# Mending the node rows that cross a partition: a gather and scatter in DRAM replaced by one-hot products in SBUF

## The diff under test

The gather, the combination and the scatter on `running` are gone. After a pass, DVE makes for each of the 25 tiles a 128x128 one-hot of which partition's carried value belongs to which node (`fix_hot`), copies the joined states to SBUF, and PE spreads them by one f32 product for each tile into three banks used in turn. Once a group of node rows has landed, DVE combines it with the spread rows: one addition for a group in the attention, one operation for each tile in a max round, with a limit that leaves unmended nodes as they are. SiLU now waits for that. In the rounds within the loop the mending of group g+2 follows the reading of product g on DVE, and the spreading of group g+3 stands ahead of the transposition of group g on PE.

```diff
 def read_nodes(pass_no, order):
-                pool.wait_ge(state_ready, pass_no + 1)
                 pool.wait_ge(scan_slot_free, (pass_no + 1) * CHUNKS + RING)
-                pool.sem_inc(gathering, 1)
-                gather(fix_rows[:], running[order], fix_row[order][:], fix_read)
-                pool.wait_ge(fix_made, pass_no + 1)
-                pool.sem_inc(gathering, 1)
-                scatter(running[order], fix_row[order][:], fix_rows[:], fix_written)
-                pool.wait_ge(fix_written, (pass_no + 1) * 16)
                 pool.sem_inc(gathering, 1)
                 for g, (a, m) in enumerate(TILE_GROUPS):
                     ...
# PE
+            def spread_fixes(pass_no, groups):
+                for g in groups:
+                    a, m = TILE_GROUPS[g]
+                    pe.wait_ge(joined_copied, pass_no + 1)
+                    pe.wait_ge(fix_hots_made, pass_no + 1)
+                    if g >= FIX_RING:
+                        pe.wait_ge(nodes_fixed, pass_no * NTG + g - FIX_RING + 1)
+                    for j in range(m):
+                        last = nc.tensor.matmul(fix_ps[g % FIX_RING][:, j, :], fix_hot[:, a + j, :], joined,
+                                                start=True, stop=True)
+                    last.then_inc(fix_spread, 1)
             with pe.Fori(0, ROUNDS - 1) as r:
                 fetch(r + P_MAX, D)
                 join(r + P_MAX)
+                spread_fixes(r + P_MAX, range(FIX_RING))
                 product(r + J_CONV + 1, ...,
-                        lambda g: pe.wait_ge(silu_made, r * NTG + g + 1))
+                        lambda g: pe.wait_ge(silu_made, r * NTG + g + 1),
+                        lambda g: spread_fixes(r + P_MAX, range(g + FIX_RING, min(g + FIX_RING + 1, NTG))))
# ACT
-                        act.wait_ge(nodes_read[g], r * (16 * m) + 16 * m * (P_MAX + 1))
+                        act.wait_ge(nodes_fixed, r * NTG + P_MAX * NTG + g + 1)
                         nc.scalar.activation(R[:, a:a + m, :], R[:, a:a + m, :], ACT.Silu).then_inc(silu_made, 1)
# DVE, new_table
+                if ahead:
+                    ahead(0)
+                    ahead(1)
                 for g in read_product(job, add):
                     dve.wait_ge(product_read, job * NTG + g + 1)
                     dve.sem_inc(table_ready, 1)
                     if g < early:
                         group_parts(g)
+                    if ahead and g + 2 < NTG:
+                        ahead(g + 2)
# DVE, end of scan_edges
+                for t in range(TILES):
+                    last = v.tensor_scalar(fix_hot[:, t, :], iota_nodes[:], fix_at[order][:, t:t + 1], None, ALU.is_equal)
+                last.then_inc(fix_hots_made, 1)
                 ...
-                dve.wait_ge(fix_read, (pass_no + 1) * 16)
-                step(v.tensor_tensor(fix_rows[:], fix_rows[:], joined_ps, op))
-                dve.sem_inc(fix_made, 1)
+                step(v.tensor_copy(joined, joined_ps))
+                dve.sem_inc(joined_copied, 1)
                 if more:
                     first_hots(pass_no + 1)
+            def fix_group(pass_no, op, g):
+                a, m = TILE_GROUPS[g]
+                dve.wait_ge(nodes_read[g], 16 * m * (pass_no + 1))
+                dve.wait_ge(fix_spread, pass_no * NTG + g + 1)
+                got = fix_ps[g % FIX_RING]
+                if op == ALU.add:
+                    last = v.tensor_tensor(R[:, a:a + m, :], R[:, a:a + m, :], got[:, 0:m, :], ALU.add)
+                else:
+                    for j in range(m):
+                        last = v.scalar_tensor_tensor(out=R[:, a + j, :], in0=got[:, j, :], scalar=unfixed[:, a + j:a + j + 1],
+                                                      in1=R[:, a + j, :], op0=ALU.add, op1=ALU.max)
+                last.then_inc(nodes_fixed, 1)
```

More of the change, by code:

```diff
@@ L55 @@
 ZERO_ROW = PAD_EDGES
-SPARE = PAD_EDGES + 1
-SCAN_ROWS = SPARE + P
+SCAN_ROWS = ZERO_ROW + 1
+FIX_RING = 3
 WIDE = D + HEADS
@@ L242, in build @@
         take = carver(edge_rows[:])
+        fix_hot = take([TILES, P])
+        take = carver(edge_rows[:])
         cells_T = [take([TILES * P]) for u in range(2)]
@@ L294, in build @@
         end_of_first = [sb("end_of_first_s", [P, 1]), sb("end_of_first_d", [P, 1])]
-        fix_row = [sb("fix_row_s", [P, 1], I32), sb("fix_row_d", [P, 1], I32)]
+        fix_at = [sb("fix_at_s", [P, TILES]), sb("fix_at_d", [P, TILES])]
+        unfixed = sb("unfixed", [P, TILES])
+        node_part = [sb("node_part_first", [P, TILES], I32), sb("node_part_last", [P, TILES], I32)]
         unbroken = [sb("unbroken_s", [P, P]), sb("unbroken_d", [P, P])]
@@ L301, in build @@
         diag = sb("diag", [P, P])
+        iota_nodes = diag
         state = sb("state", [P, D])
         joined_T = sb("joined_T", [P, P + 1])
-        fix_rows = sb("fix_rows", [P, D])
+        joined = iota_i[:].bitcast(F32)
         logit = sb("logit", [P, K, HEADS])
@@ L333, in build @@
         joined_ps = bank[4][:, 0:P]
+        fix_ps = [bank[5 + r][:, :].rearrange("p (j d) -> p j d", j=GROUP) for r in range(FIX_RING)]
         unbroken_ps = bank[4][:, 0:P]
@@ L422, in build @@
         joined_made = sem("joined_made")
-        fix_read = sem("fix_read")
-        fix_made = sem("fix_made")
-        fix_written = sem("fix_written")
+        joined_copied = sem("joined_copied")
+        fix_hots_made = sem("fix_hots_made")
+        fix_spread = sem("fix_spread")
+        nodes_fixed = sem("nodes_fixed")
         nodes_read = [sem(f"nodes_read{g}") for g in range(NTG)]
@@ L499, in _ @@
                 sp.dma_start(r[ZERO_ROW:ZERO_ROW + 1, :], terms[0:1, 0:D // HEADS, :].rearrange("p s h -> p (s h)"))\
-                    .then_inc(zeros_stored, 16)
-                sp.dma_start(r[SPARE:SCAN_ROWS, :], terms[:, 0:D // HEADS, :].rearrange("p s h -> p (s h)"))\
                     .then_inc(zeros_stored, 16)
@@ L630, in _ @@
             sp.wait_ge(out_stored, 16 * NTG)
-            sp.wait_ge(zeros_stored, 16 * 5)
+            sp.wait_ge(zeros_stored, 16 * 3)
             sp.wait_ge(table_stored, 16 * NTG * (ROUNDS + 2))
@@ L686, in read_nodes @@
                         gather(R[:, t, :], running[order], last_row[order][:, t:t + 1], nodes_read[g])
-            pool.wait_ge(zeros_stored, 16 * 5)
+            pool.wait_ge(zeros_stored, 16 * 3)
             read_first_ends(0)
@@ L905, in product_of_sums, with product @@
                     last.then_inc(product_made, 1)
-            def product(job, t_job, tiles, weight, ready):
+            def product(job, t_job, tiles, weight, ready, before=lambda g: None):
                 def transposes(g):
                     a, m = TILE_GROUPS[g]
+                    before(g)
                     ready(g)
@@ L958, in _ @@
             join(P_ATT)
+            spread_fixes(P_ATT, range(NTG))
             product(J_CONV, T_CONV, H, w_2[:, 0, :], inputs(3))
@@ L962, in _ @@
                 join(r + P_MAX)
+                spread_fixes(r + P_MAX, range(FIX_RING))
                 product(r + J_CONV + 1, r + T_CONV + 1, R, w_2[:, bass.ds(r + 1, 1), :].rearrange("p a o -> p (a o)"),
-                        lambda g: pe.wait_ge(silu_made, r * NTG + g + 1))
+                        lambda g: pe.wait_ge(silu_made, r * NTG + g + 1),
+                        lambda g: spread_fixes(r + P_MAX, range(g + FIX_RING, min(g + FIX_RING + 1, NTG))))
             fetch(P_MAX + ROUNDS - 1, D)
             join(P_MAX + ROUNDS - 1)
+            spread_fixes(P_MAX + ROUNDS - 1, range(NTG))
             pe.wait_ge(table_ready, NTG * (ROUNDS + 2))
@@ L1311, in split_parts, with new_table @@
                 step(v.tensor_copy(part(2), rest))
-            def new_table(job, add, early):
+            def new_table(job, add, early, ahead=None):
                 def group_parts(g):
@@ L1339, in fixes @@
                 step(v.tensor_tensor(tmp_2[:], tmp_2[:], cont[order][:, 0:1], ALU.mult))
-                step(v.tensor_scalar(tmp_1[:], row[:], float(SPARE), None, ALU.add))
-                step(v.scalar_tensor_tensor(out=tmp_3[:], in0=end_of_first[order][:], scalar=-1.0,
-                                            in1=tmp_1[:], op0=ALU.add, op1=ALU.subtract))
+                step(v.tensor_copy(tmp_3[:], key0_i[order][:]))
+                step(v.tensor_scalar(tmp_3[:], tmp_3[:], 4.0 * PAD_NODES, None, ALU.add))
                 step(v.tensor_tensor(tmp_3[:], tmp_3[:], tmp_2[:], ALU.mult))
-                step(v.tensor_tensor(fix_row[order][:], tmp_3[:], tmp_1[:], ALU.add))
+                step(v.tensor_scalar(tmp_3[:], tmp_3[:], -4.0 * PAD_NODES, None, ALU.add))
+                step(v.tensor_scalar(fix_at[order][:], iota[:, 0:TILES], -1.0, tmp_3[:], ALU.mult, ALU.add))
+                if order:
+                    step(v.tensor_scalar(node_part[0][:], start[order][:], 1.0 / STEPS, -0.4994, ALU.mult, ALU.add))
+                    step(v.tensor_scalar(tmp_t[:], end[order][:], -1.0, None, ALU.add))
```

(22 more changed lines are left out.)

## What the kernel has to compute

```python
def _max_agg_conv(x, src, dst, W, b, n_nodes):
    h = jnp.einsum('nd,od->no', x, W) + b
    m = jax.ops.segment_max(h[src], dst, num_segments=n_nodes)
    return jnp.where(jnp.isneginf(m), 0.0, m)
for i in range(N_LAYERS - 1):          # N_LAYERS = 5
    x = _max_agg_conv(x, src, dst, Ws[i], bs[i], n)
    x = jax.nn.silu(x)
x = _max_agg_conv(x, src, dst, Ws[N_LAYERS - 1], bs[N_LAYERS - 1], n)

# edge attention: the per-edge messages are summed for each node
msg = attention[:, :, None] * Wh[dst]
h_prime = jnp.zeros_like(Wh).at[src].add(msg)
```

## Where the time went without the edit

| what | value |
|---|---|
| time, median of 3 runs (lowest to highest) | 7228.18 us (7218.88 to 7238.19) |
| the profiled execution: its own time, its span | 7221.67 us, 7219.9 us |
| busy: PE, DVE, POOL, ACT | 83%, 76%, 65%, 17% |
| chain that ended last: POOL, PE, issue, DVE, DMA | 32%, 24%, 19%, 18%, 5% |
| one scan step, L1518, 128x128 f32 from SBUF | 343 ns |
| the same stretch, next pass: first edge gather on POOL | 3293.67 us |
| the same stretch, next pass: first product L811 on PE | 3295.93 us |

### Its profile

How to read it: one execution, slowest core, us unless ns; L and a number is a source line. 1 busy time by engine, 2 the same in 40 slices (tenths; PEclk the granted TensorE clock), 3 DMA queues, 4 the chain that set the end, 5 groups by cost and what they waited for, 6 DMA issues and landing times.

```text
span 7219.9 us, 129252 instructions
## 1 busy us (share of the span) xinstructions
PE 5993.4 (83%) x37821; PEld 3716.6 (51%) x37822; DVE 5474.2 (76%) x16478; ACT 1242.8 (17%) x2469; POOL 4718.0 (65%) x4567
## 2 busy tenths in 40 slices
PE   2774458489998499978999699996999879995998
PEld 2662225345554355545555355553555445553776
DVE  9888998889998787766877678776887767776223
ACT  0442444111111111111111111111111110000112
POOL 0887777077777477766777677776777767776000
PEclk9786889789999799998999899998999989997999
DMA  1222226233333233333333333332333333333321
GB/s 55 79 81 65 90 91 197 69 91 116 111 114 114 68 128 127 120 120 97 127 127 122 102 119 127 120 125 92 127 127 125 120 98 126 120 124 116 101 82 55
DMA packets 346618, 779.06 MB, mean 108 GB/s; under 512 B 110778, under 2 KB 236504, under 8 KB 310648
## 3 DMA queue, kind: packets, MB, share of 16 engines
q1 hardware_dynamic: 160824, 491.77, 18.3%
q0 software_dynamic: 145920, 249.73, 13.7%
q10 hardware_dynamic: 39744, 36.19, 1.9%
HBM read 409.09 MB, written 368.25 MB: 108 GB/s over the span
## 4 chain that ended last, share of the span: by engine, by line
POOL 32%; PE 24%; issue 19%; DVE 18%; DMA 5%; DVEq 2%; ACT 0%; POOLq 0%; SPq 0%
POOL edge_rows L643 30%; PE psum L811 12%; PE psum L875 4%; PE psum L869 4%; DMA edge_rows<-table,src_i 4%; DVE edge_rows L1518 3%; DVE hot_area L1468 3%; PE psum L860 2%; DVE hot_area L1412 2%; DVE hot_area L1415 2%; POOL R L643 2%; DVE region L1219 1%; DVE region L1148 1%; DVE edge_rows L1148 1%; DVEq L1407 1%
## 5 line engine op out<-in xcount | busy, mean ns | idle before, releaser
L811 PE MATMUL psum<-region,hot_area 128*128 128x384 bf16 (+1 forms) x27600 | 4557.5, 327 | 180.4 <-DVE hot_area L1468 123.8
L811 PEld LDWEIGHTS psum<-region,hot_area 128*128 128x128 bf16 x27600 | 2672.3, 97 | 2064.6 <-DVE hot_area L1468 189.6
L643 POOL DMA_INDIRECT edge_rows<-table,src_i x2990 | 2975.6, 995 | 1035.5 <-issue 911.8
L1468 DVE TENSOR_SCALAR hot_area<-ids_row,node_id 128x512 bf16<-128x512 int16 x6900 | 2331.9, 362 | 203.3 <-PE psum L811 195.4
L1518 DVE SCALAR_TENSOR_TENSOR edge_rows<-edge_rows,key 128x128 f32<-128x128 f32 x3680 | 1260.8, 343 | 544.3 <-DMA edge_rows<-table,src_i 538.8
L647 POOL DMA_INDIRECT payload_sorted<-sorted_sb,dst_i x782 | 869.2, 1112 | 405.4 <-issue 238.1
L643 POOL DMA_INDIRECT edge_rows<-wide_table,dst_i x598 | 685.9, 1147 | 182.2 <-issue 182.2
L1053 ACT ACTIVATE region<-psum 128x384 f32<-128x384 f32 (+1 forms) x1104 | 454.3, 498 | 2026.5 <-PE psum L811 2024.6
L1427 DVE TENSOR_TENSOR region<-region,psum 128x512 f32<-128x512 f32 (+1 forms) x336 | 206.0, 629 | 377.8 <-PE psum L869 375.7
L849 PE MATMUL psum<-hot_area 128*128 128x400 bf16 x992 | 238.4, 395 | 228.8 <-DVE hot_area L1415 228.8
L1053 ACT ACT_TABLE_LOAD x110 | 141.1, 1283 | 1505.8 <-PE psum L811 1504.6
(11 more groups left out here) (286 smaller groups left out, 3712.1 us busy)
## 6 DMA issues: line engine op xcount, KB each, us to landing
running_d<-edge_rows SPq DMA_DIRECT2D x230, 1088.0 KB
hot_area<-pair_counts SPq DMA_DIRECT2D x34, 1600.0 KB
running_s<-edge_rows SPq DMA_DIRECT2D x46, 1088.0 KB
edge_rows<-table,src_i POOLq DMA_INDIRECT x2990
pair_counts<-hot_area SPq DMA_DIRECT2D x200, 200.0 KB
ids_row<-fetched_ids_d ACTq DMA_DIRECT2D x230, 128.0 KB, 3.0
R<-pair_counts SPq DMA_DIRECT2D x16, 1600.0 KB
H<-hi_rows SPq DMA_DIRECT2D x47, 544.0 KB
```

The source lines that it names most:

```text
L643: pool.indirect_dma_start(out=out_, out_offset=None, in_=table_, in_offset=bass.IndirectOffsetOnAxis(ap=index, axis=0)).then_inc(done, 16)
L811: last = nc.tensor.matmul(fetched_ps[s][j][:, 0:PARTS * width], node_hot[g][:, b, j * P:(j + 1) * P], parts[:, t, :, 0:width], start=t == ...
L1468: made = v.tensor_scalar(node_hot[g][:, b, 0:KP[s] * P], ids_row[s][:], node_id[:, t:t + 1], None, ALU.is_equal)
```

## Expected

The handover ending each of six passes, where everything waits for node rows, was taken to bound the kernel. Four loop rounds +46 us, attention pass and last round together -13, sum +33: 7260 us, range 7228 to 7284.

## Measured

Run time stayed within half a per cent, up by 0.39%.

The changed kernel takes 7255.07 us, median of six runs (7251.24 to 7260.74), against 7230.56 us for the kernel before, timed together with it: a ratio of 1.0039, 95% interval 1.0028 to 1.0050, so some 24 to 28 us slower. One of the six executions of the kernel before took 23950.0 us; the median of the other five is 7228.18 us.

The account below looks back on a forecast made before the run.

Parts of the forecast that it names:

- What goes: Handover ending each of six passes: without the mending gather, node rows come 9.0 us earlier, 54 us in all.
- The ring at about 8.8 us a group: Four loop rounds: mending waits on splitting the previous product, about 8.8 us a group against gathers' 5.0; +46 us in all.
- its walk: Seven groups followed through a loop-round handover: last split ends near 3307.5, against 3295.93 for the next pass's first product.
- The attention pass keeps 5 of its 9 us: Handover after the attention pass: about 5 of 9 us saved remain, since added additions, 0.69 a group, lie on busy DVE.
- The last round keeps 8 of its 9 us: Handover after the last round: about 8 of the 9 us saved by the earlier node rows remain.
- The strongest way to the other side: Loop rounds: waits hidden better, gathers' pace stays, most of 9 us comes through; near 7185 us; faster by over 0.3%: 0.12.

## Afterwards

### Why the prediction was right

The prediction gave 7260 us, range 7228 to 7284, and slower; 7255.07 us was measured. Its sum was +33 us: +46 in the four rounds within the loop, -5 in the attention pass, -8 in the last round. The traces have +38.7, -1.4 and -10.1, together +27.2: the sum came out within 6 us partly because the errors of its terms, -7, +4 and -2 us, go against each other.

**The main cause.** In the four rounds within the loop the change puts the mending of group g+1 on DVE behind the reading and splitting of product g-1, and the product stands on PE behind the transposition of group g, which needs group g mended. That ring takes 8.5 us a group (SiLU 0.63, transposition 1.12, product 1.92, reading and splitting 3.65, mending 1.12, with small gaps and overlaps) where the node rows land every 5.0 us. A handover takes 69.0 us instead of 59.3. Two runs show that it is this dependence. With mending put before splitting, and all the same work, the handover took 55.7 us and the kernel 7200.5 us, against 69.0 us and 7255.1 us with splitting first. With only the dependence put into the kernel before, by a semaphore and without any work, the handover took 71.4 us and the kernel 7266.5 us, against 59.3 us and 7223.7. That is +12.1 us a handover. The changed kernel's +9.7 is, by an estimate from these runs, this 12.1 less 8.9 for the earlier start of the node gathers, and 6.5 for the mending operations in the same ring (1.12 us in each of five periods) and a DVE that is ready later.

**What goes: 9.0 us in each of the six passes, paid in full because the handover is where everything waits.** Right for five passes. The node gathers start 4.48 us after the state's transposition instead of 13.48. With the mending left out and nothing in its place, and DVE's first hots kept away from the first gather, a handover shrank by 8.9 us and the kernel took 7167.7 us against 7223.2: -55.5, where the prediction has six times 9.0, or 54. That the totals agree is partly luck: the last pass gave 13.7 us and not 9.0, and the six handovers of that kernel sum to 58.6 us less. That a later start of the next pass is paid in full also held: four times +9.7 stands in the time, and the passes between them changed by 1.4 us in the mean, less than they differ among themselves in one execution (up to 4.5 us).

**The ring at about 8.8 us a group, the next pass 11.5 us later.** The mechanism was right, the size too large: +9.7. The periods from mending to mending in the first such handover were 8.2, 9.0, 8.5, 8.5 and 5.7 us. Five periods of 8.8 us would end 4.1 us later, and 3.1 of these lie in the last one. Its mending, of the one tile of group 6 (counted from 0), stands behind the reading of product 4 but behind no splitting: the last three groups are split only when all products are read. The prediction gives its walk only by its end, so that it missed this is likely and not certain; the ring of four periods, 8.5 us in the mean, it had within 0.3 us. Against the shorter ring stands a later start: the next pass's first hots took 7.6 us instead of 6.7 while gathers ran beside them, so that the first mending began 14.2 us after the state's transposition.

The prediction took product and transposition at their long durations, and in the first two periods they were shorter. The windows view of the changed kernel shows the granted clock of PE in two stretches of this handover:

```profile
core 0: us, PE busy (x) PEld busy (x) DVE busy (x) ACT busy (x) POOL busy (x), PEclk, DMA share, GB/s
...
3257.00:3268.00 11.00, 5.90 (x37) 5.53 (x36) 4.48 (x10) 1.11 (x2) 8.56 (x9) 0.84 0.29 79
3268.00:3307.10 39.10, 12.11 (x50) 10.48 (x50) 22.29 (x49) 4.42 (x9) 7.08 (x9) 0.53 0.15 48
```

The third column from the end is the clock as a share of full speed: 0.84 in the first stretch, at the upper level of 2.4 GHz for most of it, 0.53 in the second, nearly all at 1.2 GHz. In the first the two products took 1.06 and 1.30 us, in the second 1.92. The ring was no shorter for it: the first two periods are 8.6 us in the mean, the two at the lower clock 8.5. There the spreading for a later group (1.50 and 2.08 us) stands on PE ahead of the transposition, which began 1.0 and 1.3 us after its SiLU had ended, against 0.06 us later on. So the spreading took back about what the clock gave; no run varies the clock by itself, and this is read from the rows only.

**The attention pass keeps 5 of its 9 us.** Too much: it keeps 1.4. The first operation on node rows began 14.1 us after the state's transposition, against 20.7 before, 6.6 us earlier and not 9.0, because DVE came to it only after the one-hots (5.0 us) and the first hots, which took 7.6 us instead of 6.8 while gathers ran beside them. Then six additions of 0.72 us with their gaps and one of 0.32 take 4.6 of the 6.6 on a DVE that is never idle for long there. The step that failed is that the prediction took these additions off the whole 9.0 us, although it had itself put DVE's readiness later than the first landing.

**The last round keeps 8 of its 9 us.** It keeps 10.1. In the kernel before the mending gather of that pass took 5.9 us to land, and its scatter 4.2, against 2.4 and 2.3 in the other passes, while two loads of 1,600 KB of pair counts ran; the first node gather started 18.9 us after the transposition instead of 13.5. The change takes both transfers away, so it saved 14.4 us of start there. Against that stand the mending operations: after the last round DVE works on the node rows without a gap from its first mending on, 5.0 us a group, with the added 1.12 among them.

**The strongest way to the other side, 7185 us, if the ring kept the pace of the gathers.** It did not come with this order. With the mending put before the splitting, most of it does: 7200.5 us, periods of 4.9 to 5.7 us in the first such handover.

### What to carry to other kernels

When work is put on an in-order engine "one step ahead", write down the cycle that it closes: what the next engine waits for, what of this engine's own queue stands before it, and whether that in turn needs the next engine. If the cycle is longer than the pace of the transfers, work that nobody waits for yet, here the splitting, goes behind the operation that others wait for: one swap of two steps was worth 49 to 55 us here, on a change that by itself lost 24 to 28. And a start that is brought forward has to be checked against what runs beside it at the new place.

### What the runs showed of the hardware that was not expected

**A gather on POOL that starts well within a back-to-back run of DVE operations can be held to the end of the run; most transfers that ran beside such a run were not.** The run is 25 operations TENSOR_SCALAR from int16 to bf16, 128x512, each 0.35 us long and one each 0.26 us. Where POOL had been idle for 11 us and its first node gather started 2.9 or 2.3 us into it, the gather took 5.07 us (mending left out) and 5.19 us (one one-hot), until 0.8 us after the run's end, in all four handovers after max rounds; in the kernel before, where it starts at the run's last three operations, it took 1.62 us. Where the gather came first, it and its followers kept to about 0.94 us and overlapped with the DVE operations, one of which took some 0.54 us instead of 0.34 each time; the whole run took 7.5 to 7.6 us instead of 6.65. Starting the run after the first gather brought it back to 0.94 us and the kernels gained 12.9 and 12.2 us.

Other starts within the same run were not held. In the attention pass of the kernel without mending and with its hots held back, the gather started 0.1 us after the run's start, behind 18 us of idleness, and took 1.07 us. The scatter of the kernel before starts 0.56 us into the run, behind 2.7 us of idleness, and took 1.00 us, as in the last pass, which has no such run:

```profile
3244.37 1.00 POOL L647 DMA_INDIRECT running_d<-fix_rows,fix_row_d  x1 [2.72 <-DVEq L1548]
```

And the changed kernel's first gather, 0.54 us before the end of the 25 one-hots in f32, took 1.04 us. So the start within a run is not enough; whether it is the kind of transfer, the operation or how far the run has come that decides, no run here separates.

By the Trainium skill, page "SBUF — State Buffer", section "Who interferes with whom", a DVE operation in a 2-port mode and GpSimd share a port pair, `tensor_scalar` can be such an operation, and "Whoever issues first gets the shared pair for the whole instruction; the other fully blocks". The traces agree with it only in part: the held gather fits the rule's direction, but it waited for the rest of the run, 4.3 us, and not for the one operation in flight, 0.35; a DVE operation beside a gather that came first lost some 0.2 us and was not blocked for the gather's 0.94; and the scatter wasn't held at all.

**Removing DVE work made the kernel slower.** With 24 of 25 one-hots left out the time rose by 29 us, since the first hots moved forward onto the first gather. 12.2 us of it came back with the first hots held until the gather was past; the rest sits in longer passes, 792.2 us each instead of 787.7, and stays open.
